# The rounded group-norm input made straight from x by two engines, and filler products from the start of the kernel

## The edit

`h_hi` is no longer rounded from `h_f`: VectorE makes the first 512 tokens of each tile from x as (x - mean) * scale, ScalarE the other 512 as scale * x + bias, for which VectorE first forms the bias -mean * scale. GpSimd makes `h_f`, one whole tile at a time. `h_low` (VectorE, `h_f` - `h_hi`) waits for all three, and the order of VectorE's work behind it changes. The products of the first units wait for the piece that they read. Of the filler products, 90 now stand ahead of the group means, 6 between the two of them, 26 and 10 around the sum of the keys' weights; before there were 12 and 18 around that sum and none earlier.

```diff
--- before.py
+++ after.py
@@ -67,8 +67,7 @@
     QK_ORDER = [0, CT, 1, 2, CT + 1, CT + 2]
     BEFORE = -4
     QK_BEFORE = 2 * NH
-    WARM = 30
-    WARM_SHORT = 12
+    WARM_EARLY, WARM_MEAN, WARM_SHORT, WARM_LAST = 90, 6, 26, 10
 
 
     AUX = [(BEFORE, "gn", 0), (BEFORE, "gn", 1)] + [(BEFORE, "qk", i) for i in range(QK_BEFORE)]
@@ -271,8 +270,9 @@
         whi_ready = sem("whi_ready")
         wlo_ready = sem("wlo_ready")
         wlo_pool = sem("wlo_pool")
-        h_ready = sem("h_ready")
-        hhi_ready = sem("hhi_ready")
+        norm_ready = sem("norm_ready")
+        hf_pool = sem("hf_pool")
+        hhi_act = sem("hhi_act")
         hhi_dve = sem("hhi_dve")
         hlo_dve = sem("hlo_dve")
         res_ready = sem("res_ready")
@@ -308,12 +308,6 @@
             return slice(half * HALF, (half + 1) * HALF)
 
 
-        H_PIECES = [(0, tokens(half)) for half in range(NH)] + [(t, slice(0, N)) for t in range(1, CT)]
-
-        def h_pieces(t):
-
-            return NH + t
-
         FIRST_KEYS = HIGHS.index(("qk", 2 * NH - 1)) + 1
 
         def max_operands(u, second):
@@ -434,17 +428,13 @@
                 for t in range(CT):
                     if h == LO:
                         pe.wait_ge(hlo_dve, t + 1)
-                    elif w == HI and piece == FIRST_Q and t == CT - 1:
-                        pe.wait_ge(hhi_dve, 1)
-                    elif w == HI and piece == FIRST_Q and t > 0:
-                        pe.wait_ge(hhi_ready, h_pieces(t))
                     for half in range(NH):
                         i = first_unit + half
                         number = AUX_NUMBER["qk", i]
-                        if first and t == 0:
-                            pe.wait_ge(hhi_ready, half + 1)
-                            if free_before(number):
-                                pe.wait_ge(aux_free, free_before(number))
+                        if w == HI and h == HI and piece == FIRST_Q:
+                            pe.wait_ge(hhi_act if half else hhi_dve, t + 1)
+                        if first and t == 0 and free_before(number):
+                            pe.wait_ge(aux_free, free_before(number))
                         mm = qk_terms(aux_bank(number), i, [(t, w, h)], first and t == 0, last and t == CT - 1)
                         if last and t == CT - 1:
                             mm.then_inc(aux_full, 1)
@@ -617,12 +607,14 @@
                     mm.then_inc(last_full, 1)
 
             pe.wait_ge(const_done, 4)
-            for i in range(2):
-                aux("gn", i)
+            keep_warm(WARM_EARLY)
+            aux("gn", 0)
+            keep_warm(WARM_MEAN)
+            aux("gn", 1)
             w_all_sum(Q)
             keep_warm(WARM_SHORT)
             w_all_sum(K)
-            keep_warm(WARM - WARM_SHORT)
+            keep_warm(WARM_LAST)
             first_qk_units()
             for s in range(FIRST_PERIOD, FIRST + STEPS, 2):
                 g = s - FIRST
@@ -683,10 +675,10 @@
                 act.wait_ge(w_scaled, i + 1)
                 nc.scalar.activation(hi[:, t, o], st[:, t, o], ACT.Copy, scale=w_down[:, i:i + 1]).then_inc(whi_ready, 1)
 
-            def h_high(n):
-                t, c = H_PIECES[n]
-                act.wait_ge(h_ready, n + 1)
-                nc.scalar.copy(h_hi[:, t, c], h_f[:, t, c]).then_inc(hhi_ready, 1)
+            def h_high(t):
+                c = tokens(1)
+                act.wait_ge(norm_ready, 1)
+                nc.scalar.activation(h_hi[:, t, c], x_res[:, t, c], ACT.Identity, bias=gn[:, 12:13], scale=gn[:, 11:12]).then_inc(hhi_act, 1)
 
             def aux_high(kind, i):
                 n = AUX_NUMBER[kind, i]
@@ -736,8 +728,8 @@
             for i in (Q, K):
                 w_square(i)
             w_high(FIRST_Q)
-            for n in range(len(H_PIECES) - 1):
-                h_high(n)
+            for t in range(CT):
+                h_high(t)
             w_high(FIRST_K)
             w_high(OTHER_Q)
             w_high(OTHER_K)
@@ -817,14 +809,14 @@
                 nc.vector.scalar_tensor_tensor(lo[:, t, o], st[:, t, o], w_down[:, i:i + 1], hi[:, t, o], ALU.mult, ALU.subtract)\
                     .then_inc(wlo_ready, 1)
 
-            def h_norm(t, c):
-                nc.vector.tensor_scalar(h_f[:, t, c], x_res[:, t, c], gn[:, 0:1], gn[:, 11:12], ALU.subtract, ALU.mult).then_inc(h_ready, 1)
+            def h_high(t):
+                c = tokens(0)
+                nc.vector.tensor_scalar(h_hi[:, t, c], x_res[:, t, c], gn[:, 0:1], gn[:, 11:12], ALU.subtract, ALU.mult).then_inc(hhi_dve, 1)
 
             def h_low(t):
-                if t == CT - 1:
-                    dve.wait_ge(hhi_dve, 1)
-                else:
-                    dve.wait_ge(hhi_ready, h_pieces(t))
+                dve.wait_ge(hf_pool, t + 1)
+                dve.wait_ge(hhi_dve, t + 1)
+                dve.wait_ge(hhi_act, t + 1)
                 nc.vector.tensor_tensor(h_lo[:, t, :], h_f[:, t, :], h_hi[:, t, :], ALU.subtract).then_inc(hlo_dve, 1)
 
             def aux_out(kind, i):
@@ -961,15 +953,14 @@
                     w_power_of(Q)
                 dve.wait_ge(dve_step, steps_done[0])
                 chain(nc.vector.scalar_tensor_tensor(y1, a, 1.5, y, ALU.add, ALU.mult))
-            for t, c in H_PIECES:
-                h_norm(t, c)
+            nc.vector.scalar_tensor_tensor(gn[:, 12:13], gn[:, 0:1], -1.0, gn[:, 11:12], ALU.mult, ALU.mult).then_inc(norm_ready, 1)
+            for t in range(CT):
+                h_high(t)
+            w_low(FIRST_Q)
             pair_power = w_power(K)
-            dve.wait_ge(h_ready, len(H_PIECES))
-            nc.vector.tensor_copy(h_hi[:, CT - 1, :], h_f[:, CT - 1, :]).then_inc(hhi_dve, 1)
-            w_low(FIRST_Q)
+            h_low(0)
             w_low(FIRST_K)
-            for t in range(CT - 1):
-                h_low(t)
+            h_low(1)
             w_power(V)
             h_low(CT - 1)
             score_factors(pair_power)
@@ -1049,11 +1040,16 @@
                     nc.gpsimd.tensor_tensor(lo[:, tile, o], st[:, tile, o], hi[:, tile, o], ALU.subtract).then_inc(wlo_pool, 1)
 
 
+            pool.wait_ge(norm_ready, 1)
+            for t in range(CT):
+                nc.gpsimd.tensor_scalar(h_f[:, t, :], x_res[:, t, :], gn[:, 0:1], gn[:, 11:12], ALU.subtract, ALU.mult).then_inc(hf_pool, 1)
             pool.wait_ge(kdiff_ready, 1)
             w_low(LOWS_BY_POOL[0])
             w_low(LOWS_BY_POOL[1])
             pool.wait_ge(bias_loaded, 16)
-            pool.wait_ge(h_ready, len(H_PIECES))
+            pool.wait_ge(hhi_dve, CT)
+            pool.wait_ge(hhi_act, CT)
+            pool.wait_ge(hf_pool, CT)
             for t in range(CT):
                 nc.gpsimd.tensor_scalar(x_res[:, t, :], x_res[:, t, :], bias_sb[:, t:t + 1], 1.0, ALU.add, ALU.mult).then_inc(res_ready, 1)
 
```

## The computation

```
x: (8, 384, 32, 32) float32;  G = 32 groups, 8 heads of D = 48, N = 1024 tokens
h   = (x - mean_g) / sqrt(var_g + 1e-5)          # group norm of each image
qkv = h.T @ w_qkv.T                              # (N, 3*384)
att = softmax(q @ k.T * D**-0.5)                 # each head, N x N
out = x + (att @ v) @ w_proj.T + b_proj
```

## Where the time went without the edit

| | |
|---|---|
| median of 3 runs | 186.26 us (185.41 to 186.79) |
| profiled execution | 184.92 us, its span 183.2 us on the slowest core |
| spans of the cores | 181.9 to 183.2 us |
| busy TensorE / VectorE / ScalarE / GpSimd | 163.9 / 145.7 / 131.1 / 100.2 us |
| share of the span | 89% / 80% / 72% / 55% |

### One profiled run, no edit

One profiled execution on the slowest core, in us unless ns is written; L12 is line 12 of the kernel. 1 busy time (PEld: TensorE's weight loads), 2 busy tenths in 40 slices (PEclk: granted clock), 3 DMA queues, 4 the chain that ended last, 5 costly groups with the idle time before them and its releaser, 6 DMA issues. The chain is left out here.

```text
span 183.2 us, 5083 instructions; the slowest of 8 cores (181.9 to 183.2 us)
## 1 busy us (share of the span) xinstructions
PE 163.9 (89%) x1936; PEld 101.2 (55%) x1936; DVE 145.7 (80%) x351; ACT 131.1 (72%) x214; POOL 100.2 (55%) x106
## 2 busy tenths in 40 slices
PE   0039999996998999999999999999999999999992
PEld 0038443463466656565656776575665665756550
DVE  1469795674587878789998989999999999967354
ACT  2039674594497799898888989988999998863210
POOL 7200007931245446557655757688779779899000
PEclk9999999999999999999999999999999999999999
DMA  5994002552433224021303130030030000000036
GB/s 136 231 322 170 0 0 71 141 155 60 115 92 76 56 66 103 1 61 30 90 1 86 20 78 9 6 97 4 0 100 0 4 5 0 4 2 4 0 115 229
DMA packets 12744, 12.55 MB, mean 69 GB/s; under 512 B 6448, under 2 KB 7984, under 8 KB 12720
## 3 DMA queue, kind: packets, MB, share of 16 engines
q1 hardware_dynamic: 12720, 12.23, 25.2%
HBM read 3.93 MB, written 1.57 MB: 30 GB/s over the span
## 5 line engine op out<-in xcount | busy, mean ns | idle before, releaser
L1070 POOL TENSOR_TENSOR p_lo<-p_f 128x512 f16<-128x512 f32 x64 | 76.9, 1205 | 45.9 <-ACT p_f L711 45.2
L711 ACT ACTIVATE p_f<-score_ps 128x1024 f32<-128x1024 f32 x64 | 65.9, 1032 | 7.6 <-PE score_ps L559 5.9
L880 DVE TENSOR_TENSOR p_lo<-p_f 128x512 f16<-128x512 f32 x64 | 50.8, 797 | 0.9 <-ACT p_f L711 0.9
L866 DVE CUSTOM_DVE_ANT_0 pair_max<-sm_ps,excess 128x512 bf16<-128x512 f32 x64 | 43.5, 680 | 2.9 <-issue 2.3
L734 ACT ACTIVATE excess<-sm_ps 128x512 f32<-128x512 f32 x64 | 38.5, 602 | 5.5 <-PE sm_ps L527 4.6
L574 PE MATMUL o_ps<-v_sb,p_f 128*128 128x97 f16 x512 | 40.6, 204 | 1.0 <-DVE v_sb L845 0.6
L574 PEld LDWEIGHTS o_ps<-v_sb,p_f 128*128 128x128 bf16 x512 | 36.7, 97 | 6.1 <-issue 2.0
L576 PE MATMUL o_ps<-v_sb,p_lo 128*128 128x49 f16 x512 | 39.6, 184 | 0.0
L576 PEld LDWEIGHTS o_ps<-v_sb,p_lo 128*128 128x128 f16 x512 | 36.3, 96 | 0.7
L549 PE MATMUL score_ps<-qh,kh 49*128 49x512 f16 x128 | 25.0, 377 | 1.6 <-issue 1.1
L554 PE MATMUL score_ps<-qh,kl 48*128 48x512 f16 x128 | 25.0, 376 | 0.0
(11 more groups left out here) (137 smaller groups left out, 277.3 us busy)
## 6 DMA issues: line engine op xcount, KB each, us to landing
p_f<-w_qkv_t SPq DMA_DIRECT2D x3, 576.0 KB, 9.3
x_res<-x SPq DMA_DIRECT2D x6, 256.0 KB, 5.8
out<-x_res SPq DMA_DIRECT2D x6, 256.0 KB, 2.1
qh<-qk SPq DMA_DIRECT2D x12, 96.0 KB, 2.4
ql<-qk SPq DMA_DIRECT2D x12, 96.0 KB, 2.4
kh<-qk SPq DMA_DIRECT2D x12, 96.0 KB, 2.4
kl<-qk SPq DMA_DIRECT2D x12, 96.0 KB, 2.4
wp_st<-w_proj_t SPq DMA_DIRECT2D x1, 576.0 KB, 11.1
```

The source lines that it names most:

```text
L711: nc.scalar.activation(p_f[:, r:r + 2, :].rearrange("p r n -> p (r n)"), score_all[:, b * HALF:(b + 2) * HALF], ACT.Exp, scale=SCALE)\
L866: nc.vector.tensor_tensor_reduce(pair_max[:, k % 2, :], sm_ps[1][:], excess[:, k % 2, :], 1.0, LEAST, ALU.add, ALU.max, max_row[:, n % 2, ...
L880: nc.vector.tensor_tensor(p_lo[:, r, :], p_f[:, r, :], p_hi[:, r, :], ALU.subtract).then_inc(plo_dve, 1)
L1070: nc.gpsimd.tensor_tensor(p_lo[:, r, :], p_f[:, r, :], p_hi[:, r, :], ALU.subtract).then_inc(plo_pool, 1)
```

## Measured

New time over old: 1.0326, so slower.

The kernel with the change took 193.28 us in the median of 6 runs, against 186.11 us for the kernel before. The ratio is 1.0326, with a 95% interval of 1.0277 to 1.0376. The profiled execution took 191.49 us. Its cores spanned 188.8 to 189.8 us, where they spanned 181.9 to 183.2 before.

The account below looks back on a forecast made before the run. The serial chain ahead of the first attention step (statistics, scale, rounded input, first products, query and key units) sets the order; of 2.5 us gained 1.4 remains, so 186.26 - 1.4 = 184.9 us, range 183.7 to 186.3.

Parts of the forecast that it names:

- a rounded input that is ready earlier: Ahead of the first attention step: VectorE's three half pieces take 1.6 us, ScalarE's three run from about 15.4 to 17.2.
- a TensorE that is already fast: Condition at the first unit's products: if TensorE is already fast, the twelve end near 18.7 instead of 21.2 us.
- The step that failed: GpSimd's float32 tiles, at 1.1 us each, end before 19 us, so VectorE's subtractions do not hold more back.
- a shift passes through this stretch: From 60 to 175 us TensorE is busy 113.7 of 115; a shift passes through and nothing there shrinks.
- The strongest way to a slower kernel: 90 early products at 0.115 us spacing end at 13.3, delaying group means 2.1 us: about 187.5; slower by over 1% 0.08.
- The twelve products of the first unit: On TensorE, behind the rounded input: they end near 18.7 us instead of 21.2, which is 2.5 us earlier.
- ScalarE's pieces: ScalarE's three pieces of the rounded input take 616 ns each at most, from about 15.4 to 17.2 us.
- The low weight products of the keys: On TensorE, behind the sum of V's weights: they start near 21.2 us instead of 22.62.
- The gain of 1.4 us: What remains of the 2.5 us when the four units are read, at 25.20 us before the change.
- The second term that was too small: VectorE's part of the rounded input: three half pieces at 544 ns at most, 1.6 us, less when pipelined.

## Afterwards

### Why the prediction was wrong

The forecast was 184.9 us, 0.7% faster, from a rounded input that is ready earlier and a TensorE that is already fast. Measured were 193.28 us and a ratio of 1.0326, so 3.3% slower, well outside of the range of 183.7 to 186.3 us.

**The main cause is one instruction on GpSimd.** The change lets GpSimd form the float32 normalised input as (x - mean) * scale, 128 x 1024 elements an instruction. Each took 4.3 to 4.8 us and the three 13.95. On GpSimd the subtraction of a per-partition value is what is slow: (x - mean) * 1.0 took 3.70 us where VectorE gave way to it, (x + b) * 1.0 on the same shape and types 1.12, a multiplication 1.12, and scale * x + bias, which gives the same values up to rounding, 1.19 alone. The rest of the 4.83 us, some 1.1, is the meeting with VectorE: beside VectorE's low tile at its full pace the subtraction with one operand also took 4.77. With x * scale * 1.0 in all three tiles, which leaves the mean out, the ratio to the kernel before fell from 1.0326 to 1.0033 (0.998 to 1.0086). Multiply and add, with a later start, brought it to 0.9991 (0.9914 to 1.0069). The Trainium skill, "GPSIMD Engine Reference", section 4.1 on engine selection, says in its row on elementwise addition, multiplication and maximum that work with one input runs on GpSimd at roughly line rate. The multiplication and the addition here agree with it, at 1.12 us for 1024 elements where VectorE took 0.54 for 512; the subtraction, also of one input, took 3.70, and there the measurement decides.

**The step that failed.** The prediction priced the float32 tiles "at the 1.1 us of its like operation on 1024 elements" and had them finished before 19 us. That row was an addition of the bias, followed by a multiplication with 1.0; the engine, the shape and the types were alike, the operation was not. With 4.8 us a tile the last was finished at 29.3, and TensorE, which needs the low part of each tile in turn, stood idle for 1.54 and 4.22 us (core 1).

**How the loss is made up.** VectorE's last low tile began at 29.17 us in the mean of the cores, against 22.92: 6.2 us. While TensorE waited its granted clock fell from 1.00 to 0.50, and on core 1 it worked at the lower level, 1.2 GHz, from 30.6 to 35.8 us. That brought the key differences to 34.93 us, against 27.58: 7.35. With filler products in the waits the clock stayed at 1.00 and they came at 33.58, so the fall is worth 1.3 us. Of the 7.35 us some 0.6 was made good before 60 us: the 13th of the 64 steps of the row maxima began 6.8 us late (66.87 against 60.10), the last one still 6.8 (162.17 against 155.41), and the cores ended 6.7 us later in the mean (189.2 against 182.5). That a shift passes through this stretch was forecast.

**The strongest way to a slower kernel** that the prediction named was another: that the 90 early products run at the slow spacing and hold up the group means. They ended at 10.89 us, before the means were due (11.65 in that trace). (Its 187.5 us is also not the sum of its terms: 184.9 and 2.1 are 187.0.) With these fillers alone in the kernel before, the first unit was read 0.9 us earlier than before (24.10 against 24.99). About half of that is a gain that the prediction had left out: from the statistics of x to the first piece of the input it took 3.55 us in place of 4.00.

**A condition that held on four of eight cores.** The forecast asked for a TensorE that is fast when the rounded input arrives. On cores 1, 3, 6 and 7 it was, and the first product on the input began at 15.8 to 16.2 us. On the others the granted clock fell to 0.50 near 13 us (its mean from 14 to 20 us was 0.53 to 0.78), and the product began at 17.0 to 18.0. On core 0 TensorE had been busy 1.2 of the 3 us before the fall. It changed nothing in the outcome, since on all eight cores the first unit was read 16.1 us after the scale was ready; why these four cores and not the others is open.

**Right in kind.** The twelve products of the first unit ended near 19.7 us on core 1 (18.7 forecast, 21.2 before); the forecast had ScalarE's pieces at 0.62 us each, the price of a plain rounding, and with scale and bias they took 0.80. The low weight products of the keys were forecast at 21.2 us. With multiply and add, begun when VectorE had made its pieces, they came at 21.29 on one core, but at 22.08 in the mean of the cores (22.42 before).

**The gain of 1.4 us did not come without the subtraction either.** The second term that was too small is what VectorE and GpSimd cost each other. A half piece of the input on VectorE took 0.54 us alone and 1.35 beside GpSimd, where the prediction had 1.6 us for all three; with GpSimd's fast form the three took 3.08 us. When GpSimd was made to wait for them, its own tiles took 2.2 and 2.5 us beside VectorE's work in place of 1.19. Either way the first unit was read at 25.4 to 26.2 us, later than before the change (24.99). A kernel in which the two do not meet at all was not run. The Trainium skill, "SBUF — State Buffer", section "Who interferes with whom", says that GpSimd shares VectorE's second pair of ports, that VectorE meets it there in its two-port modes and with two inputs in SBUF, and that the order of issue decides who waits. The pairs 0.54 and 1.35 us on VectorE, and 1.19 and 2.23 us on GpSimd, agree that each can be held up by the other. The page also says of the two-port modes that the first to issue has the ports for its whole instruction; in the changed kernel a half piece begun at 15.61 us took its 0.54 us inside the tile that GpSimd had begun at 15.35, so this does not show with every tile, and the measurement decides.

### What to carry to other kernels

A price taken from a row has to match the arithmetic operation too, and not only the engine, the shape and the types: on GpSimd, for float32 tiles like these, write (x - mean) * scale as scale * x + bias, with the bias -mean * scale formed once. When an engine that was free takes over work from VectorE, count what the two cost each other on both sides; GpSimd's 55% of busy time in the profile said nothing about that. And a wait of TensorE ahead of dense work is to be priced with the products behind it at half the clock, which was worth 1.3 us here.

### What the runs showed that was not expected

- GpSimd, float32 tile of 128 x 1024, one input: multiply by a per-partition value and a constant 1.12 us; add a per-partition value and multiply by a constant 1.12; multiply and add with two per-partition values 1.19; subtract a per-partition value and multiply by a constant 3.70. Subtract and multiply with two per-partition values took 4.83 beside VectorE's low tile; alone it is estimated at 3.8 from the 4.77 and 3.70 us of the form with one.
- When VectorE's subtraction of two tiles met GpSimd's subtraction, either VectorE took 2.13 us in place of 1.23, or GpSimd 4.77 in place of 3.70; in one execution both came out, on core 1 one after the other.
- With the gaps of TensorE filled, three of eight cores fell to the lower level near 51 us instead, and the slowest core gained nothing. That the filling moved the fall there is not shown: without it, one core of eight fell between 43 and 50 us in each of the traces of the kernel with the fillers alone, of the one in which GpSimd's three tiles had three forms, of the one with x * scale * 1.0 and of the one with multiply and add. In those of the kernels before and after none did.
- In the trace of the kernel before, the granted clock is shown as 1.00 from the start, but products of 128 x 512 followed each other every 0.43 us until about 20 us and every 0.22 behind it; ahead of its first change the recorded clock did not tell the level, and the spacing of the products did.
